# Projections of Q, K and V one section earlier, and Q and K stacked on every fourth partition

## The edit

**One section up.** `c.proj` is now i + 2 in both sections. A section with s = 0 now projects K of pair i+2 (it becomes the light one), a section with s = 1 Q and V of the same pair i+2 (heavy). PE, DVE and POOL swap their two section bodies with it, so the bodies follow each other in turn as before, but each Q, K and V is made one section earlier against the attention that uses it. The first norm moves along.

**Spreads.** Q of pair i+1 is spread in (i, 0), and is needed at the end of (i, 1); K of pair i+2 is spread in (i, 1), after the store where it was ahead of it, and with the load of x behind it as before.

**A third buffer of V**, since V now lies a section longer.

**Stacks over all partitions.** Part n of the stack now lies on partitions n, n+4, n+8, ... (`STEP = 4`); for K the first head of each two on partitions below 64 and the second above. Every fourth partition (n = 3) stays zero in both stacks, for which `q_stk` too is cleared in the setup. The score matmuls have 128 rows instead of 96.

```diff
-    STACK = len(TERMS) * PAIR_HD
+    STEP = P // PAIR_HD
-        q_stk = [sb(f"q_stk{n}", [STACK, HB, DC, 2, P], F32R) for n in range(2)]
-        k_stk = [sb(f"k_stk{n}", [STACK, 2, HB, DC, 2, P], F32R) for n in range(2)]
-        v_sb = sb("v_sb", [P, 2, 2, HEADS, VW])
+        q_stk = [sb(f"q_stk{n}", [P, HB, DC, 2, P], F32R) for n in range(2)]
+        k_stk = [sb(f"k_stk{n}", [P, 2, HB, DC, 2, P], F32R) for n in range(2)]
+        v_sb = sb("v_sb", [P, 3, 2, HEADS, VW])
...
                     nc.gpsimd.memset(k_stk[n][:, :, :, :, :, :].bitcast(F32), 0.0)
+                    nc.gpsimd.memset(q_stk[n][:, :, :, :, :].bitcast(F32), 0.0)
...
-                self.proj = i + 1 + s
+                self.proj = i + 2
-                self.spread = 0 <= i + 1 < PAIRS
-                self.norm = s == 1 and 0 <= i + 2 < PAIRS
+                self.spread = self.proj - 1 + s
+                self.spreads = 0 <= self.spread < PAIRS
+                self.norm = s == 0 and self.projects
...
                 def spread_k(c):
-                    p = c.even // 2 + 1
+                    p = c.spread
                     sp.wait_ge(k_hi, 2 * p + 2)
                     sp.wait_ge(k_lo, 2 * p + 2)
                     wait(sp, s_mm[1], 2 * p - 2)
                     for n, part in enumerate(K_STACK):
                         for a in range(2):
-                            at = n * PAIR_HD + a * HD
-                            sp.dma_start(k_stk[p % 2][at:at + HD, a].rearrange("e h c s k -> e h (c s k)").bitcast(F32),
+                            rows = slice(64 * a + n, 64 * a + 64, STEP)
+                            sp.dma_start(k_stk[p % 2][rows, a].rearrange("e h c s k -> e h (c s k)").bitcast(F32),
...
                 def spread_q(c):
-                    p = c.even // 2 + 1
+                    p = c.spread
...
-                        sp.dma_start(q_stk[p % 2][n * PAIR_HD:(n + 1) * PAIR_HD].rearrange("e h c s q -> e h (c s q)").bitcast(F32),
+                        sp.dma_start(q_stk[p % 2][n:P:STEP].rearrange("e h c s q -> e h (c s q)").bitcast(F32),
...
                 def body(c):
-                    if c.spread:
-                        if c.s == 0:
+                    if c.s == 0:
+                        if c.spreads:
+                            spread_q(c)
+                        if c.more:
+                            load_ctx(c)
+                        if c.down:
+                            store(c)
+                    else:
+                        if c.down:
+                            store(c)
+                        if c.spreads:
                             spread_k(c)
-                        else:
-                            spread_q(c)
-                    if c.s == 1 and c.more:
-                        load_ctx(c)
-                    if c.down:
-                        store(c)
-                    if c.s == 0 and c.more:
-                        load_x(c)
+                        if c.more:
+                            load_x(c)
...
-                        last = nc.tensor.matmul(B6[VW * j:VW * (j + 1), g * P:(g + 1) * P], v_sb[:, (c.t // 2) % 2, c.s, n, :],
+                        last = nc.tensor.matmul(B6[VW * j:VW * (j + 1), g * P:(g + 1) * P], v_sb[:, (c.t // 2) % 3, c.s, n, :],
...
-                    wait(act, pv_mm[1], 2 * c.proj - 2)
+                    wait(act, pv_mm[1], 2 * c.proj - 4)
```

More of the change, by code:

```diff
@@ L483, in values @@
                     if c.projects:
-                        pe.wait_ge(q_cp if c.s == 0 else k_cp, c.pair(0))
+                        pe.wait_ge(k_cp if c.s == 0 else q_cp, c.pair(0))
                     pe.wait_ge(p_ok[half], c.tile(0))
@@ L516, in inputs_t @@
                 def inputs_t(c):
-                    if c.s == 1:
+                    if c.s == 0:
                         pe.wait_ge(c_ld, 16 * c.pair(0))
@@ L531, in project_qk @@
                 def project_qk(c):
-                    src, n_w, done = (c_t, 1, k_mm) if c.s == 1 else (xn_t, 0, q_mm)
-                    for s_ in (ctx_hi, ctx_lo) if c.s == 1 else (xn_hi, xn_lo):
+                    src, n_w, done = (c_t, 1, k_mm) if c.s == 0 else (xn_t, 0, q_mm)
+                    for s_ in (ctx_hi, ctx_lo) if c.s == 0 else (xn_hi, xn_lo):
                         pe.wait_ge(s_, c.pair(0))
@@ L563, in gate_up @@
                         if c.projects:
-                            pe.wait_ge(ctx_cp if c.s == 1 else xn_cp, c.pair(0))
+                            pe.wait_ge(ctx_cp if c.s == 0 else xn_cp, c.pair(0))
                     else:
@@ L581, in down @@
                     pe.wait_ge(x1_ok, min(c.tile(2), N_SEQ))
-                    if c.s == 1 and c.spread:
+                    if c.s == 0 and c.spreads:
                         pe.wait_ge(v_ok, c.even + 4)
@@ L596, in body @@
                     if c.s == 0:
+                        if c.ffn:
+                            quant_t(c)
+                        if c.attn:
+                            scores(c.t, 1)
+                        if c.outp:
+                            out_natural(c)
+                        if c.projects:
+                            inputs_t(c)
+                        if c.down:
+                            hidden_t(c)
+                        if c.outp:
+                            out_t(c)
+                        if c.down:
+                            down(c)
+                        if c.ffn:
+                            gate_up(c, 0)
+                        if c.outp:
+                            out_proj(c)
+                        if c.projects:
+                            project_qk(c)
+                        if c.attn:
+                            shifted_t(c, 0)
+                        if c.ffn:
+                            gate_up(c, 1)
+                        if c.attn:
+                            shifted_t(c, 1)
+                        if c.ahead:
+                            scores(c.t + 1, 0)
+                        if c.attn:
+                            values(c, 1)
+                            values(c, 0)
+                    else:
                         if c.ffn:
@@ L629, in body @@
                             values(c, 0)
[L630 to L658, removed]
-                        if c.attn:
-                            values(c, 1)
-                            values(c, 0)
                 walk(pe, body)
@@ L693, in inputs_t @@
                 def inputs_t(c):
-                    read, dst, free, done = (ctx_tr, c_f, ctx_lo, ctx_cp) if c.s == 1 else (xn_tr, x_f, xn_lo, xn_cp)
+                    read, dst, free, done = (ctx_tr, c_f, ctx_lo, ctx_cp) if c.s == 0 else (xn_tr, x_f, xn_lo, xn_cp)
                     act.wait_ge(read, c.pair(0))
@@ L699, in project_qk @@
                 def project_qk(c):
-                    read, dst, bias, free, done = (k_mm, k_f, bk_c, k_lo, k_cp) if c.s == 1 else (q_mm, q_f, bq_c, q_lo, q_cp)
+                    read, dst, bias, free, done = (k_mm, k_f, bk_c, k_lo, k_cp) if c.s == 0 else (q_mm, q_f, bq_c, q_lo, q_cp)
                     act.wait_ge(read, c.pair(0))
@@ L718, in project_v @@
                     act.wait_ge(v_mm, c.pair(0))
-                    wait(act, pv_mm[1], 2 * c.proj - 2)
-                    nc.scalar.copy(v_sb[:, c.proj % 2, :, :, 0:HD].rearrange("p s h d -> p (s h) d"),
+                    wait(act, pv_mm[1], 2 * c.proj - 4)
+                    nc.scalar.copy(v_sb[:, c.proj % 3, :, :, 0:HD].rearrange("p s h d -> p (s h) d"),
                                    B7.rearrange("p (a d) -> p a d", d=HD)).then_inc(v_ok, 2)
@@ L748, in body @@
                         exp(c, 1)
-                    if c.projects and c.s == 0:
+                    if c.projects and c.s == 1:
                         project_v(c)
@@ L871, in body @@
                             top(c, 0)
+                            shift(c)
+                        if c.outp:
+                            out_natural(c)
+                        if c.attn:
+                            top(c, 1)
+                        if c.outp:
+                            out_t(c)
+                        if c.down:
+                            result(c)
+                        if c.norm:
+                            norm_stats(c)
+                        if c.outp:
+                            residual(c)
+                        if c.ffn:
+                            gated(c, 0)
+                        if c.norm:
+                            first_norm(c)
+                        if c.outp:
+                            row_scales(c)
+                        if c.ffn:
+                            gated(c, 1)
+                            hidden_scales(c)
+                    else:
+                        if c.attn:
+                            top(c, 0)
                         if c.outp:
@@ L885, in body @@
                             norm_stats(c)
[L886 to L910, removed]
                         if c.ffn:
@@ L1006, in body @@
```

(12 more changed lines are left out.)

## The program it belongs to

```
x = x + tanh(g_xattn) * mha(layernorm(x), ctx, ctx)    # 16 heads of 16, causal, biases on q, k, v, o
x = x + tanh(g_ffn)   * ffn(layernorm(x))
# ffn: bitlinear(silu(bitlinear(x, w_gate)) * bitlinear(x, w_up), w_down)
# bitlinear: rows quantised to 8 bits by their own maximum, weights to -1, 0, 1; inner width 1024
```

## The kernel as it stood

| | us |
|---|---|
| median of three runs (1936.98 to 1938.53) | 1938.46 |
| the profiled execution | 1936.33 |
| its span, first to last instruction | 1934.6 |

### One profiled run, no edit

The page is one execution under the profiler, slowest core; times in us unless marked ns, Lnnn a source line. Parts: engine busy times, 40 slices in busy tenths (PEclk is TensorE's granted clock), DMA queues, the critical chain, the costliest instruction groups (busy, mean ns, idle before and its releaser), DMA issues.

```text
span 1934.6 us, 45147 instructions
## 1 busy us (share of the span) xinstructions
PE 1625.9 (84%) x15430; PEld 1299.7 (67%) x15430; DVE 1568.9 (81%) x3481; ACT 1193.7 (62%) x2505; POOL 1125.7 (58%) x1743
## 2 busy tenths in 40 slices
PE   3688888888888888888888888888888888888874
PEld 2577667667677667767767767766766766776652
DVE  4388888888888888888888888888888888888884
ACT  2466666666666666666666666666666666666652
POOL 3556666566565665665666656656666556566631
PEclk9899999999999999999999999999999999999997
DMA  3654554555555555546455455455554555545520
GB/s 106 95 89 75 87 87 77 90 83 82 87 81 86 83 80 90 84 80 90 79 84 89 75 90 84 80 88 80 84 85 80 88 82 81 90 81 85 84 42 11
DMA packets 116595, 158.25 MB, mean 82 GB/s; under 512 B 14609, under 2 KB 66961, under 8 KB 116369
## 3 DMA queue, kind: packets, MB, share of 16 engines
q1 hardware_dynamic: 115088, 155.24, 50.5%
q10 hardware_dynamic: 1280, 0.14, 0.1%
HBM read 37.88 MB, written 16.78 MB: 28 GB/s over the span
## 4 chain that ended last, share of the span: by engine, by line
PE 36%; DMA 22%; issue 15%; ACT 9%; DVE 8%; POOL 4%; SPq 4%; POOLq 0%; ACTq 0%; DVEq 0%
DMA q_stk<-q_t 22%; PE psum L488 7%; PE psum L569 6%; PE psum L470 5%; PE psum L554 5%; SPq L432 4%; PE psum L585 3%; PE psum L478 3%; ACT h_t L709 3%; PE psum L463 3%; POOL q_t L977 3%; PE psum L511 3%; DVE h L790 2%; DVE gu L786 2%; ACT c_f L697 2%
## 5 line engine op out<-in xcount | busy, mean ns | idle before, releaser
L763 DVE TENSOR_REDUCE row_max<-psum 128x8 f32<-128x1024 f32 x256 | 311.3, 1216 | 18.7 <-PE psum L470 17.8
L672 ACT ACTIVATE s_low<-psum,row_max 128x128 f32<-128x128 f32 x1024 | 280.3, 398 | 16.8 <-DVE row_max L763 16.8
L679 ACT ACTIVATE prob_t<-psum 128x1024 f32<-128x1024 f32 x256 | 262.2, 1025 | 30.5 <-PE psum L478 26.3
L478 PE MATMUL psum<-ident,s_low 128*128 128x128 f32 x2048 | 266.5, 274 | 0.1
L478 PEld LDWEIGHTS psum<-ident,s_low 128*128 128x128 f32 x2048 | 236.3, 142 | 24.6 <-DVE s_low L770 0.3
L966 POOL TENSOR_SCALAR hq<-h,sm 128x1024 f16<-128x1024 f32 x128 | 142.9, 1116 | 180.7 <-DVE sm L842 180.7
L786 DVE SCALAR_TENSOR_TENSOR gu<-th,psum 128x512 f32<-128x512 f32 x256 | 174.9, 683 | 83.9 <-ACT th L687 83.9
L946 POOL TENSOR_SCALAR xc<-x,ln 128x256 f32<-128x256 f32 x128 | 61.3, 479 | 303.3 <-DVE ln L811 303.3
L470 PE MATMUL psum<-k_stk,q_stk 96*128 96x256 f32 x1024 | 204.9, 322 | 36.9 <-DMA q_stk<-q_t 36.9
L687 ACT ACTIVATE th<-psum,sm 128x512 f32<-128x512 f32 x256 | 184.6, 721 | 79.1 <-PE psum L569 79.1
L470 PEld LDWEIGHTS psum<-k_stk,q_stk 96*128 96x128 f32 x1024 | 153.8, 190 | 94.1 <-issue 66.4
(11 more groups left out here) (111 smaller groups left out, 3662.8 us busy)
## 6 DMA issues: line engine op xcount, KB each, us to landing
k_stk<-k_t SPq DMA_DIRECT2D x384, 128.0 KB, 4.3
q_stk<-q_t SPq DMA_DIRECT2D x192, 256.0 KB, 5.7
c_in<-in_ctx SPq DMA_DIRECT2D x64, 256.0 KB
x_in<-in_x SPq DMA_DIRECT2D x64, 256.0 KB
out<-y SPq DMA_DIRECT2D x128, 128.0 KB
g_nat<-in_L_ffn_w_gate SPq DMA_DIRECT2D x1, 1024.0 KB, 8.5
g_nat<-in_L_ffn_w_up SPq DMA_DIRECT2D x1, 1024.0 KB, 10.9
g_nat<-in_L_ffn_w_down SPq DMA_DIRECT2D x1, 1024.0 KB, 12.7
```

Of the source, the lines that this page charges most:

```text
L478: last = nc.tensor.transpose(S_B[half][:, n * P:(n + 1) * P], s_low[:, HPC * half + n, :], ident[:, :])
L672: last = nc.scalar.activation(s_low[:, HPC + n, :], S_B[1][:, n * P:(n + 1) * P], ACT.Identity, bias=row_max[:, HPC + n:HPC + n + 1])
L679: nc.scalar.activation(prob_t[:, HPC * half:HPC * (half + 1), :].rearrange("p h k -> p (h k)"), S_B[half], ACT.Exp).then_inc(p_ok[half], 1)
L763: nc.vector.tensor_reduce(out=row_max[:, HPC * half:HPC * (half + 1)], in_=S_B[half].rearrange("p (h k) -> p h k", k=P), axis=AX.X, op=ALU ...
```

## Timing with the edit

Faster: a run takes 1.0% less time than it did.

| | before | after |
|---|---|---|
| median of the runs, us | 1937.72 (four runs, 1934.77 to 1938.53) | 1916.57 (four runs, 1916.33 to 1919.18) |
| profiled execution / its span, us | 1936.33 / 1934.6 | 1916.38 / 1914.7 |
| ratio after to before | | 0.9897, 95% interval 0.9879 to 0.9914 |

The changed kernel is 1.0% faster. The forecast was 1919.2 us, the range 1908 to 1931.

A forecast was written before the change was run, and what follows sets the result against it. Bound by a ring of waits between engines, PE 87% and DVE 84% busy. 62 x 0.35 = 21.7 us gained, less 2.4 net for filling and drain, takes 1938.46 to 1919.2 us; range 1908 to 1931.

The forecast's parts named there:

- Gain at the wait: End of a light section, masks to `values`: 1.72 us falls to the drain's 1.37, 0.35 us gained a period, 62 times.
- the DMA's 22% of the chain: Share of the chain in Q's DMAs into `q_stk`, 6.9 us each; claimed to be no measure of the gain.
- Both slacks: Next heavy section: `o_n` before PE's transpose, 0.52 us, and `xn_t` before the Q projection, 0.47; 0.17 and 0.12 stay.
- Rival (b): A slack at `o_n` or `xn_t` is used up: half the gain, 1930 (chance 0.14), or none, 1940.9 (0.07).
- The mechanism that was named: Q spread at 911 to 919 is needed only near 933; almost 14 us of room hides its 6.9 us.
- rival (c): Load of x queues behind K's transfers, lengthened by factor r; DVE waits from r = 1.64; 1964 at 1.75; chance 0.06.
- its signs: What would show the prediction; here, K's and Q's issues land sooner than before if rival (c) is wholly wrong.
- Filling: Second pair's Q and V come ahead of the second half's first scores; first `values` near 82.8, 3.9 us lost (3 to 6).
- Drain: Last four tiles instead of three have no projections, one V projection less: 1.5 us gained.
- Height, setup, store, x: 128-row score matmuls, POOL's extra clearing, K behind the store and the load of x: all costed at nothing.
- Rival (d): Score matmuls: full height saves drains between 96-row and other groups, up to 78 us, 1841; chance 0.02.
- Rival (a): Exponential also moves earlier or filling costs nothing; PE's whole stop of 0.50 us a period returns: 1909.9; chance 0.10.

The follow-up runs named there:

- experiment 5: In the changed kernel the two halves of `values` change places, half 0 first: 1900.48 us, ratio to before 0.9810.
- experiment 1: The changed kernel with only the stacks of Q and K put back to 96 rows, projections still one section up: 1918.63 us, ratio 0.9904.
- Experiment 2: In the kernel before, only the stacks changed, to every fourth partition and 128 rows, no section moved: 1906.40 us, ratio 0.9839.
- experiment 3: In the kernel before, only the stacks made 128 high, last 32 rows zero, parts on partitions 0 to 95 as before: 1937.16 us, ratio 1.0002.
- Experiment 7: One section up with 96-row stacks (1918.6 us), and each K spread a second time into a tile nobody reads: 2130.41 us in one run.
- experiments 2 and 6: The second of these: kernel before with stacks at a distance of four, no section moved, half 0 of `values` first: 1885.44 us, ratio 0.9732.

## Review

### Why the prediction was right, point by point

**Gain at the wait.** 0.35 us a period was forecast from 1.72 - 1.37; measured 1.38 from masks to `values`, and 0.38 in one period or 0.37 in the mean of 54. Reading the rest of the wait from the drain, where Q is no issue, was what made this good; taking the DMA's 22% of the chain or the 0.50 us of PE's wait would have given more.

**The paths behind it.** Both slacks held: PE waits for `o_n` 38.8 us in all where it waited 39.8. Rival (b) fell with the change itself, and experiment 5 shows how far they reach: `xn_t` was indeed next, but a further 0.31 us a period could still be had, more than its slack of 0.12.

**The cause.** The mechanism that was named carries the gain by itself: experiment 1, with Q as slow as before, has the period of the changed kernel. But the reasoning was incomplete. The prediction credits the whole gain to Q being made earlier ("without it the 0.35 would be gone"). Experiment 2 shows that this is wrong for this change: without the section moved the gain stays, since the distance of four has by then removed the wait. The step that failed is the one on rival (c), where the rows at 228 GB/s and at half of that were used to exclude a slower K, and not carried over to Q, though its signs have Q's issues landing sooner too. By PE's wait of 0.50 us, Q landing half a microsecond sooner should have done (an estimate; experiment 2 has it 3.2 us sooner). That leaving this out cost the forecast nothing is luck: either cause gives nearly the same gain, 0.37 or 0.41 us in the mean period, and they don't add.

**Filling.** 3.9 us were forecast, 2.5 measured. The mis-sized term is the clock: from 75.24 on the projection of K took 1.71 us, not 2.90, and the V projection before it 2.0. The forecast for the difference of the two profiled spans was 19.3 us, the measure 19.9: 1.4 better in the filling, 0.7 worse behind it. Of the 2.6 us between the forecast median and the measured one the other 2 lie in the medians: that of before is 1937.7 with the runs made beside the changed kernel, and the changed kernel's profiled execution stands 0.2 us from its median, not 2.1.

**Drain.** One V projection less and the steady gain were forecast at 23.2 us together; the measure from first to last `values` is 22.5.

**Height, setup, store, x.** Nothing, as costed: experiment 3 for the height; the load of x is waited for once, in the filling, in the changed kernel as before. Rival (d) is out by experiment 3, and rival (c) by the page after: K's DMAs land in 2.3 us instead of 4.3, so r is below 1. Experiment 7 shows that its mechanism is real where K's transfers take longer.

**Rival (a)** is out: the last exponential of the light section still starts 0.20 us after the masks (926.00 and 925.80, before 918.41 and 918.21).

### What to carry to other kernels

When a transfer is waited for, look first whether it can be made shorter where it stands, here by the partitions that it writes: that took the wait away at once, and left the pipeline as short as it was. A step moved earlier took the same wait away but paid in the filling, and the two remedies for this one wait were together worth no more than one. The size of a gain at a wait is read best from a place in the same trace where the waited-for thing is already there; what then ends last is the next thing to change.

### What the runs showed of the hardware

- A DMA from SBUF to SBUF of 256 KB took 5.7 us (median) to land on 32 partitions of one half (neighbours or every second one) and 2.5 us on 32 partitions at a distance of four over all of them. One of 128 KB onto 16 partitions took 4.3 to 4.4 us on neighbours, 2.6 at a distance of two and 2.3 at a distance of four within one half.
- While the pipeline fills, PE's granted clock moved between its two levels, 1.2 and 2.4 GHz. Twelve matmuls took 2.90 us at the lower one and 1.65 at the higher. With the slow Q the granted clock's mean from 60 to 75 us was 0.59 and 0.61 (before and experiment 3), with the fast one, in experiments 2 and 6, 0.91 and 0.83, and the first `values` came 4.0 to 5.0 us sooner. What brings it down is not shown: the stop for Q was 4.17 us in the one slow case and 1.79 in the other.
- Groups of 96 and of 128 rows follow each other on PE with no cost that these runs can tell (ratio 1.0002, 0.9993 to 1.0012, for a kernel that has 128 rows throughout).
